# Setup steps placed in the engine orders, attributes loaded in 25 pieces, and the reciprocal root taken from GpSimd to ScalarE

## The diff under test

Three things are done.

1. Most of the setup becomes tasks of the planner: the loads of columns, index rows and broadcast, the gate and bias steps, the turning of five index rows into columns (now 100x100 transposes into one bank in place of five 128x128), and the payload. The attributes are loaded in 25 pieces with due times of their own, and waits that stood ahead of all orders stand at the first users. The weights are turned through banks 4 to 7 in place of 0 to 3.
2. The reciprocal root is `exp(-0.5 * ln(var + eps))`, two ScalarE activations of 128x4, in place of an addition on VectorE and a power on GpSimd, for both norms of every group and for the messages. The ScalarE operations stand in the same fixed order as its other work.
3. Assumed spans of many tasks are set anew and the planner's clocks begin at given times, so all orders are planned anew.

```diff
-            dve.wait_ge(attr_loaded, 32)
...
+        task("sp", "columns", None, "columns", 3)
+        task("sp", "rows", None, "rows", 4)
+        task("sp", "rows wide", None, "rows wide", 8)
+        task("dve", "gate", None, "gate", 0, ("sp", "columns", None))
+        task("dve", "split", None, "split", 0, ("sp", "columns", None))
+        task("sp", "bias rows", None, "bias rows", 0, ("dve", "split", None))
+        task("sp", "zero rows", None, "bias rows", 50)
+        task("dve", "ints", None, "ints", EARLY, ("sp", "rows", None))
+        task("pe", "turn five", None, "turn five", EARLY, ("dve", "ints", None), takes=("columns", None))
+        task("dve", "columns out", None, "columns out", EARLY, ("pe", "turn five", None), frees=("columns", None))
+        for g in range(EG):
+            task("sp", "payload in", g, "payload in", PAYLOAD_DUE + g * PAYLOAD_LAG)
+        task("dve", "payload", None, "payload", RANK_DUE, ...)
...
-            sp.dma_start(payload[:, 0:FULLT, 4:PW], attr[0:FULLT * P].rearrange("(t p) f -> p t f", p=P)).then_inc(attr_loaded, 16)
+                elif op == "payload in":
+                    first, end = arg * TPG, min(arg * TPG + TPG, FULLT)
+                    sp.dma_start(payload[:, first:end, 4:PW], attr[first * P:end * P].rearrange("(t p) f -> p t f", p=P)).then_inc(attr_loaded, 16)
...
-            pe.wait_ge(idx_ready, 1)
-            pe.wait_ge(bias_ready, 48)
...
-                elif op == "var 1":
-                    dve.tensor_scalar(ve[c][:, 0, :], mv[c][:, 0, :, 1], EPS / 4, None, ALU.add).then_inc(dve_front[c], 1)
-                if op == "rstd 1":
-                    pool.wait_ge(dve_front[c], after(DVE_FRONT, use, "var 1"))
-                    pool.tensor_tensor(rs[c][:, 0, :], ve[c][:, 0, :], minus_half[:], ALU.pow).then_inc(pool_front[c], 1)
+                elif op == "log 1":
+                    act.wait_ge(dve_front[c], after(DVE_FRONT, use, "mean 1"))
+                    act.activation(rs[c][:, 0, :], mv[c][:, 0, :, 1], ACT.Ln, bias=eps[:, 0:1]).then_inc(act_front[c], 1)
+                elif op == "rstd 1":
+                    act.wait_ge(act_front[c], after(ACT_FRONT, use, "log 1"))
+                    act.activation(rs[c][:, 0, :], rs[c][:, 0, :], ACT.Exp, scale=-0.5).then_inc(act_front[c], 1)
...
+        BEGIN = {"sp": 0.7, "pool": 3.0, "act": 12.5, "pe": 11.0, "dve": 3.8}
```

More of the change, by code:

```diff
@@ L166, in gnn_kernel @@
         mv = [sb(f"mv{c}", [P, 2, TPG, 2]) for c in range(CHAINS)]
-        ve = [sb(f"ve{c}", [P, 2, TPG]) for c in range(CHAINS)]
-        shift = [ve[c][:, 1, :] for c in range(CHAINS)]
+        shift = [sb(f"shift{c}", [P, TPG])[:] for c in range(CHAINS)]
         rs = [sb(f"rs{c}", [P, 2, TPG]) for c in range(CHAINS)]
-        minus_half = sb("minus_half", [P, TPG])
+        eps = sb("eps", [P, 2])
         iotas, consts = sem("iotas"), sem("consts")
@@ L201, in gnn_kernel @@
         ms = {k: sem(f"msg_{k}") for k in
-              ("v", "stats", "mean", "var", "rstd", "turn", "x1", "xT", "exp_s", "s", "lin", "exp", "log", "sp",
+              ("v", "stats", "mean", "log var", "rstd", "turn", "x1", "xT", "exp_s", "s", "lin", "exp", "log", "sp",
                "attrT", "attr_copied", "g", "msg", "ends", "ends_taken")}
-        act_done, dve_done, pe_done, pool_done = ([sem(f"{e}_done{c}") for c in range(CHAINS)] for e in ("act", "dve", "pe", "pool"))
-        dve_front, pool_front = ([sem(f"{e}_front{c}") for c in range(CHAINS)] for e in ("dve", "pool"))
+        act_done, dve_done, pe_done = ([sem(f"{e}_done{c}") for c in range(CHAINS)] for e in ("act", "dve", "pe"))
+        dve_front, act_front = ([sem(f"{e}_front{c}") for c in range(CHAINS)] for e in ("dve", "act"))
+        act_tail = [sem(f"act_tail{c}") for c in range(CHAINS)]
         dve_tail, turned, normed = ([sem(f"{e}{c}") for c in range(CHAINS)] for e in ("dve_tail", "turned", "normed"))
@@ L260, in gnn_kernel @@
-                "ln": (0.53, 0.63), "copy": (0.50, 0.60), "small": (0.25, 0.35), "tiles act": (1.37, 1.48), "four": (0.44, 0.83), "lin": (0.86, 1.07),
+                "attr": (0.06, 2.5), "source rows": (0.06, 3.5), "first rows": (0.06, 2.5), "table out": (0.06, 3.5), "gather": (1.28, 4.3),
+                "tiny": (0.07, 0.20), "stats": (0.77, 0.86), "mean": (0.26, 0.35), "turn": (0.08, 0.16), "tiles": (1.03, 1.12),
+                "add": (0.60, 0.68), "max": (0.597, 0.68), "max bias": (0.66, 0.745), "cap": (0.335, 0.42), "exp": (0.478, 0.597), "exp bias": (0.57, 0.685),
@@ L261, in gnn_kernel @@
+                "ln": (0.522, 0.63), "copy": (0.466, 0.58), "small": (0.25, 0.35), "tiles act": (1.54, 1.64), "tiles pool": (1.20, 1.35), "four": (0.44, 0.83), "lin": (0.86, 1.07),
                 "lin bias": (1.375, 1.58), "y": (2.30, 2.53), "products": (0.89, 1.12), "products bias": (1.40, 1.63), "hot four": (1.57, 1.65),
-                "count": (0.96, 1.24), "scan": (2.2, 2.3), "offsets": (0.5, 0.7), "table": (3.5, 3.6), "hot one": (0.39, 0.47), "hot rows": (1.35, 1.42),
-                "cum": (0.24, 0.52), "place": (0.86, 1.03), "rank": (0.78, 0.86), "pos": (0.3, 0.4), "near": (2.4, 2.5)}
+                "count": (0.88, 1.2), "scan": (2.2, 2.3), "offsets": (0.5, 0.7), "table": (3.5, 3.6), "hot one": (0.39, 0.47), "hot rows": (1.21, 1.29),
@@ L264, in gnn_kernel @@
+                "cum": (0.22, 0.5), "place": (0.86, 1.03), "rank": (0.62, 0.70), "pos": (0.3, 0.4), "near": (2.4, 2.5), "copy four": (1.01, 1.13),
+                "bit": (0.06, 0.165), "columns": (5.9, 7.9), "rows": (3.2, 5.5), "rows wide": (0.4, 20.0), "payload in": (1.2, 4.0), "gate": (0.9, 1.0),
+                "split": (2.6, 2.7), "bias rows": (1.9, 3.8), "ints": (0.9, 1.0), "turn five": (1.2, 1.5), "columns out": (1.2, 1.3), "payload": (0.5, 0.6)}
         GROUP_LAG, STEP_LAG = 9.1, 0.77
+        TAIL_SET, TAIL_LAG = 6, 9.1
@@ L304, in node_tasks @@
                     z = ("dve", ("max", 0), i)
-                step("act", ("exp", k), "exp" + bias(k), z)
+                step("act", ("exp", k), "exp" + bias(k), z, ("dve", "gate", None) if k in CAPPED and i < CHAINS else None)
                 if k in CAPPED:
@@ L311, in node_tasks @@
                     to_u = STEPS[k][0] != U
-                    step("pe", ("lin", k), "lin" if to_u else "lin bias", ("dve", ("max", k), i), takes=None if to_u else (i, k + 1))
+                    step("pe", ("lin", k), "lin" if to_u else "lin bias", ("dve", ("max", k), i),
+                         ("sp", "bias rows", None) if i < CHAINS and not to_u else None, takes=None if to_u else (i, k + 1))
             step("pe", "y", "y", ("dve", LAST, i), takes=(i, "y"))
-            step("dve", "add", "add", ("pe", "y", i), old("dve", "var 2", i), frees=(i, "y"))
+            step("dve", "add", "add", ("pe", "y", i), old("act", "log 2", i), frees=(i, "y"))
             step("dve", "stats 2", "stats", ("dve", "add", i))
[L316 to L320, removed]
+            norm = norm_at(i)
+            was = (norm_at(i - CHAINS), "norm", i - CHAINS) if use else None
+            step("dve", "mean 2", "mean", ("dve", "stats 2", i), was)
+            step("act", "log 2", "tiny", ("dve", "mean 2", i), was)
+            step("act", "rstd 2", "tiny", ("act", "log 2", i))
             if norm == "act":
-                step("dve", "turn", "turn", ("pool", "rstd 2", i))
+                step("dve", "turn", "turn", ("act", "rstd 2", i))
                 step("act", "norm", "tiles act", ("dve", "turn", i))
             else:
-                step("dve", "norm", "tiles", ("pool", "rstd 2", i))
+                step(norm, "norm", "tiles pool" if norm == "pool" else "tiles", ("act", "rstd 2", i))
             if of == "node":
@@ L372, in rank_tasks @@
             task("pe", "base", None, "lin", EARLY, ("dve", "table", None))
-            move_tasks("ptr", None, ("sp", "table", None))
+            move_tasks("ptr", None, ("sp", "table", None), ("dve", "payload", None))
             for g in range(EG):
-                task("dve", "row hot", g, "hot rows", RANK_DUE + g * TPG * RANK_LAG, ("pe", "place", (g - 1) * TPG - 1) if g > 1 else None, ("dve", "row hot", g - 1) if g else ("dve", "table", None))
+                task("dve", "row hot", g, "hot rows", RANK_DUE + g * TPG * RANK_LAG, ("sp", "rows wide", None) if g == 0 else None, ("pe", "place", (g - 1) * TPG - 1) if g > 1 else None, ("dve", "row hot", g - 1) if g else ("dve", "table", None))
                 for j in range(TPG):
@@ L418, in message_tasks @@
                 task("dve", "msg gate", m, "add", due, ("pe", "msg g", m), frees=("msg lin", m))
-                task("pe", "msg ends", m, "small", due, ("dve", "msg gate", m), ("dve", "mask again", m), old_m("pe", "msg ends", 1), takes=("msg ends", m))
-                task("act", "msg ends", m, "small", due, ("pe", "msg ends", m), old_m("act", "msg ends", 1), frees=("msg ends", m))
```

(132 more changed lines are left out.)

125 lines of the change are left out of this document (39 added, 86 removed).

## The program it belongs to

```python
# part 0: three rounds of messages, summed
cur = acc = x
for _ in range(3):
    cur = segment_sum(edge_weight[:, None] * cur[dst], src, num_segments=n)
    acc = acc + cur
x = layernorm(x + acc)
# part 1: sp is softplus
g = attr @ Wg.T
s = sp(x)
u = sp(s @ Wi.T + bi)
u = u + segment_sum(sp(s[dst] @ Wj.T + bj) * g, src, num_segments=n)
for k in range(3):
    h = sp(sp(u) @ W1[k].T + b1[k])
    u = u + h @ W2[k].T + b2[k]
u = sp(u)
x = layernorm(x + gate * s + u @ Wv.T + bv)
```

## Baseline

| what | us |
|---|---|
| median of 3 runs (lowest, highest) | 1909.99 (1904.56, 1911.23) |
| the profiled execution, its own time | 1900.94 |
| span of the profiled execution | 1899.1 |
| TensorE busy (matmul) | 1677.9 |
| VectorE busy | 1672.7 |
| ScalarE busy | 1602.0 |
| GpSimd busy | 1101.8 |

### Profiler output for the unedited kernel

One profiled execution on the slowest core, in us unless ns is written; L12 is line 12 of the kernel. 1 busy time (PEld: TensorE's weight loads), 2 busy tenths in 40 slices (PEclk: granted clock), 3 DMA queues, 4 the chain that ended last, 5 costly groups with the idle time before them and its releaser, 6 DMA issues.

```text
span 1899.1 us, 26425 instructions
## 1 busy us (share of the span) xinstructions
PE 1677.9 (88%) x7089; PEld 925.7 (49%) x7089; DVE 1672.7 (88%) x5939; ACT 1602.0 (84%) x3137; POOL 1101.8 (58%) x1088
## 2 busy tenths in 40 slices
PE   0889998999999988998899889989999999999983
PEld 0444554445545445554455455556655544444442
DVE  2999999999999988998898888987999889999972
ACT  0468888888888877998898889988999999999992
POOL 0117778333333346875786677577888874555543
PEclk9999999999999988999999999997999999999996
DMA  7101111111111164445668676564663221111100
GB/s 220 33 33 47 43 35 46 35 53 40 41 47 35 46 152 157 125 126 100 118 119 118 97 118 126 101 103 91 114 111 93 86 83 53 43 41 43 36 22 16
DMA packets 144447, 149.22 MB, mean 79 GB/s; under 512 B 47620, under 2 KB 104562, under 8 KB 144044
## 3 DMA queue, kind: packets, MB, share of 16 engines
q1 hardware_dynamic: 116972, 104.69, 18.3%
q0 software_dynamic: 25744, 42.19, 15.8%
q10 hardware_dynamic: 1584, 0.66, 0.1%
HBM read 92.06 MB, written 55.85 MB: 78 GB/s over the span
## 4 chain that ended last, share of the span: by engine, by line
DVE 25%; POOL 21%; PE 19%; ACT 16%; issue 9%; DMA 6%; SPq 2%; POOLq 0%; ACTq 0%; DVEq 0%
PE bank L923 7%; POOL G L677 7%; DVE EL L1220 4%; ACT EL L769 4%; POOL masks L662 4%; DVE EL L1223 3%; ACT S L777 3%; ACT EL L762 3%; DVE EL L1213 2%; POOL row_buf L667 2%; PE bank L911 2%; ACT EL L760 2%; POOL rs L691 2%; POOL rs L685 2%; DVE X L1124 2%
## 5 line engine op out<-in xcount | busy, mean ns | idle before, releaser
L923 PE MATMUL bank<-EL,wT 128*128 128x512 f32 x1476 | 790.8, 633 | 52.3 <-DVE EL L1223 31.8
L769 ACT ACTIVATE EL<-EL 128x512 f32<-128x512 f32 x984 | 592.3, 630 | 38.8 <-DVE EL L1213 31.7
L760 ACT ACTIVATE EL<-bank,cols 128x512 f32<-128x512 f32 x492 | 328.9, 682 | 47.2 <-PE bank L923 25.8
L923 PEld LDWEIGHTS bank<-EL,wT 128*128 128x128 f32 x1476 | 237.0, 191 | 265.7 <-issue 123.6
L762 ACT ACTIVATE EL<-bank 128x512 f32<-128x512 f32 x492 | 288.3, 592 | 77.2 <-PE bank L923 57.3
L677 POOL DMA_INDIRECT G<-totals,meta x300 | 300.8, 1003 | 84.8 <-issue 81.3
L1223 DVE SCALAR_TENSOR_TENSOR EL<-EL,bank 128x512 f32<-128x512 f32 x492 | 330.5, 676 | 17.6 <-ACT EL L769 15.3
L1220 DVE SCALAR_TENSOR_TENSOR EL<-bank,cols,EL 128x512 f32<-128x512 f32 x369 | 270.6, 741 | 32.6 <-ACT EL L769 31.3
L691 POOL TENSOR_TENSOR rs<-ve,minus_half 128x4 f32<-128x4 f32 x123 | 132.1, 1074 | 205.1 <-DVE ve L1197 203.2
L685 POOL TENSOR_TENSOR rs<-ve,minus_half 128x4 f32<-128x4 f32 x123 | 134.7, 1096 | 189.7 <-DVE ve L1173 187.6
L1213 DVE TENSOR_SCALAR EL<-EL 128x512 f32<-128x512 f32 x492 | 208.4, 431 | 30.2 <-ACT EL L760 27.8
(11 more groups left out here) (177 smaller groups left out, 2633.1 us busy)
## 6 DMA issues: line engine op xcount, KB each, us to landing
X<-in_x SPq DMA_DIRECT2D x98, 256.0 KB, 2.7
out<-S SPq DMA_DIRECT2D x98, 256.0 KB, 2.3
totals<-G SPq DMA_DIRECT2D x75, 256.0 KB, 3.3
G<-sorted_src SPq DMA_DIRECT2D x1, 6400.0 KB, 20.0
row_buf<-sorted_src SPq DMA_DIRECT2D x25, 256.0 KB, 3.4
X<-totals SPq DMA_DIRECT2D x25, 256.0 KB, 2.8
row_buf<-in_src SPq DMA_DIRECT2D x1, 6250.0 KB, 19.5
G<-totals,meta POOLq DMA_INDIRECT x300, 4.3
```

Source lines behind the costliest of these rows:

```text
L760: act.activation(EL[c], bank[:, site_bank(arg, k), :], ACT.Exp, bias=cols[:, SITE_COL[k]:SITE_COL[k] + 1]).then_inc(act_done[c], 1)
L769: act.activation(EL[c], EL[c], ACT.Ln, bias=1.0).then_inc(act_done[c], 1)
L923: pe.matmul(bank[:, to, :], wT[:, w_at, :], EL[c], start=False, stop=True, skip_group_check=True).then_inc(pe_done[c], 1)
```

## On the chip

Run time went up by 8.9%.

The changed kernel takes 2076.73 us (median of 4 runs, 2072.39 to 2079.83), the kernel before 1910.61 us beside it. The ratio is 1.0885, with a 95% interval from 1.0858 to 1.0912: slower by 8.9%, where 1870 us and a gain were forecast. The profiled execution took 2078.74 us, with a span of 2076.8 us.

A forecast was written before the change was run, and what follows sets the result against it. VectorE was taken as the limit from 400 to perhaps 700 us, ScalarE over 900 us. Head, VectorE, ScalarE and root waits summed as 1910 - 22 - 16 + 20 - 22 = 1870 us, range 1843 to 1893.

The forecast's parts named there:

- the last term: Each group's two roots: wait falling from 1.27 to 0.4 us, plus roots no longer queued behind moves, together gain 22 us.
- The way in which it was to end slower: ScalarE in strict order stalls on logarithms and exponentials: 88 us paid, 24 us stalls, 1962 us; slower had chance 0.06.
- The head: Kernel start: attribute load cut in 25 pieces lets first groups and counting start at about 14 us; gain 22 us.
- VectorE's additions: 271 additions leave VectorE, about 46 us; where it is the limit, some 45 groups save 0.35 us each, 16 us.
- The shorter wait for each root: Wait for a root falls from 1.27 to 0.4 us, twice in each group; part of a 22 us gain.
- ScalarE's 542 small operations: ScalarE gains them at about 0.16 us each, at most 88 us; about 20 us charged over 900 us bound by it.

## Looking back

### Why the prediction was wrong

The main cause: taking the powers off GpSimd took away what paced its gathers. The kernel gathers rows in three rounds of 100 gathers each. In the first round before, 24 powers of about 1.1 us each stood among the gathers and took 27 us, with 5 us more of waiting for their statistics, so the gathers were 1.60 us apart on average. In the changed kernel they are 1.30 us apart. An estimated 78% of their pointers (12500 sources drawn from 50000 nodes) lead to one zero row of a table, and a 4096-byte packet of such a gather takes 1.09 us at that pace, where it took 0.77 us before, and takes 0.25 us when the pointers are spread over 128 zero rows. The DMA engines fill to 89% at only 89 GB/s, loads of x take up to 30.64 us, and TensorE, VectorE and ScalarE stand in their fixed orders: between 800 and 1500 us the kernel does 379 products of the linear layers where before it did 535. With the pointers spread over 128 zero rows and nothing else changed the changed kernel took 1867.78 us. With an unused power after every third gather, and the planner told of it, it took 1884.96 us; with the planner told alone, 2085.54 us. Why packets of one row are slow, no run here shows.

Point by point:

- *The step that failed* is the last term: "roots no longer queued behind moves" (the moves are the gathers and other indirect DMAs of GpSimd), booked as part of a gain of 22 us. The same queue was looked at from one side only. The moves had also been queued behind the roots, and the 27 us that the powers took in a round had kept the DMA engines in step. That GpSimd would issue sooner, and what that would run into, was not asked. In place of a gain, the one shared zero row, which cost the kernel before 16 us, cost the changed kernel 209 us. The DMA share of the round before, 0.72 at 119 GB/s in a window that the prediction did not read, was the warning.
- *The way in which it was to end slower* was that ScalarE pays for all its small operations and 24 us in stalls, at 1962 us. That is not what made the kernel slow. ScalarE did wait 24 us in all ahead of the 492 small operations of the groups, as that sum had it, but it waited 24.6 us ahead of them too with the zero rows spread, where the same ScalarE order belongs to a kernel that is faster than before.
- *The head, 22 us.* Right in kind, a little large: with the power back on GpSimd and the setup as changed the kernel took 1890.90 us beside 1905.65 us of the kernel before, 15 us less (4 to 18 us by the interval). The products start at 35 us, 12 us sooner than before, and not at 14, for a load of x took 20.11 us among the setup loads; the prediction had said that loads would share busy engines until about 45 us.
- *VectorE's additions, 16 us where it is the limit.* At 800 us the changed kernel had started 615 products of the linear layers, the kernel before 582: a lead of 33, about 42 us, for head and root together. With the power back on GpSimd it was 601. So 19 products, about 24 us, go with the setup and 14, about 18 us, with the root, which agrees with the terms for the head and for VectorE, 22 and 16 us, in one trace of each. The shorter wait for each root lies in the 18 us too, so VectorE's part of it is not shown; over the whole kernel VectorE's busy time fell by 27.0 us, from 1672.7 to 1645.7, and not by 46.
- *ScalarE's 542 small operations, at most 88 us busy, 20 us charged.* A logarithm takes 0.30 us and an exponential 0.21 us, where 0.16 us was taken for each, and the recorded durations sum to 135 us. ScalarE's busy time rose from 1602.0 to 1662.7 us (1658.4 us with the zero rows spread), since its records overlap; that is under the 88 us. Not all of the lead at 800 us was kept: at 1500 us the kernel with spread rows led by 47 products, at 1800 us by 32. Whether ScalarE takes that back was not tried.
- *The sum.* With the zero rows spread the kernel before took 1889.85 us and the changed one 1867.78 us. So where the shared row is out of the way in both, the change is worth 22 us (the ratios to the kernel before, 0.9914 and 0.9805, give 1.1%), about half of the 40 us forecast. That the changed kernel with spread rows lands near the forecast 1870 us is luck in part: 16 us of it is what spreading is worth in the kernel before.

That a load of x waits for packets of another queue has a rule beside it. The Trainium skill, "DMA: Bandwidth & Descriptors", section "Queues, rings and completion order", says that each DMA engine takes turns between queues a packet at a time. By that rule a long packet of the gather queue is paid by every other queue. The trace agrees in that loads of x took 19.21 and 30.64 us while the gathers' packets took 1.09 us, against 2.8 us at the median of the 49 such loads whose landing is recorded; the turns themselves no run here shows. Two stores of 256 KB had been issued on the same queue 8 and 1 us before the load of 30.64 us, so part of its time may be theirs.

### What to carry to other kernels

An engine off the critical path can be the throttle of a shared resource. Before its work is taken away, ask which transfers it will issue sooner and how busy the DMA engines already are in that stretch: a share of 0.72 at 119 GB/s, where 0.96 went with 284 GB/s from 24 to 36 us, says that they are busy with something other than bytes. Default entries of an index table should not all lead to one row in memory; spreading them over 128 rows made the same gathers over four times cheaper per packet and turned a loss of 8.9% into a gain of 2%.

### What the runs showed of the hardware

A gather whose indices mostly repeat one row in HBM was slow here, and slowest where the gathers came fastest. A packet of 4096 bytes took 0.25 us with the pointers that are to read zeros spread over 128 rows, whether a gather came every 1.57 or every 1.30 us. With all of them on one row it took 0.77 us with a gather every 1.60 us, and 1.09 us with a gather every 1.30 us. The gathered bytes are the same in all of these, and the slowest case moved the fewest GB/s. The mean pace does not settle the time alone: with a pause after every third gather (1.67 us on average) a packet took 0.63 us, and with the powers back at their uneven places (1.69 us) 0.76 us. Whether the number of gathers under way at once decides it was not tried.

The Trainium skill, "HBM Reference", section "Latency", gives 0.2 us for an access on average and 2 us under high load. The runs here show a rise without a high load in bytes: 1.09 us a packet at 89 GB/s, 0.25 us at 134 GB/s. A packet of eight rows is not one access, so no run here shows the two figures of the page themselves.
